# Reading the first 36 adjacency pieces in the operand stage of a four-layer graph network

**Trace summary.** One profiled execution on the slowest core, in us unless ns is written; L12 is line 12 of the kernel. 1 busy time (PEld: TensorE's weight loads), 2 busy tenths in 40 slices (PEclk: granted clock), 3 DMA queues, 4 the chain that ended last, 5 costly groups with the idle time before them and its releaser, 6 DMA issues. The chain is left out here.

```text
span 11453.8 us, 303826 instructions
## 1 busy us (share of the span) xinstructions
PE 9458.8 (83%) x112534; PEld 7072.6 (62%) x112904; DVE 9619.2 (84%) x10885; ACT 5038.3 (44%) x4193; POOL 3.2 (0%) x6
## 2 busy tenths in 40 slices
PE   1588888888908999999999999956999937888884
PEld 0588888888903444444444444426999927888883
DVE  3577777777968888888888888878999959999996
ACT  3555555554201111111111111107999928888883
POOL 0000000000000000000000000000000000000000
PEclk6899999999959999999999999978999969999997
DMA  6999999999432111111111111113333327777774
GB/s 214 320 288 283 284 286 286 286 284 262 107 124 63 33 32 34 34 33 33 33 34 33 34 34 33 34 56 133 101 100 100 101 101 147 152 153 153 152 153 116
DMA packets 1984010, 1498.81 MB, mean 131 GB/s; under 512 B 1675042, under 2 KB 1808674, under 8 KB 1948452
## 3 DMA queue, kind: packets, MB, share of 16 engines
q1 hardware_dynamic: 1956644, 1467.15, 50.5%
q10 hardware_dynamic: 26752, 23.54, 0.7%
HBM read 747.97 MB, written 338.69 MB: 95 GB/s over the span
## 5 line engine op out<-in xcount | busy, mean ns | idle before, releaser
L755 PE MATMUL p_rowv<-p_hot,p_parts 128*128 x16568 | 3789.5, 380 | 151.1 <-issue 72.9
L755 PEld LDWEIGHTS p_rowv<-p_hot,p_parts 128*128 128x128 bf16 x16920 | 1602.4, 98 | 2277.1 <-issue 494.2
L829 DVE TENSOR_TENSOR p_best<-p_rowv,p_best x2050 | 2509.2, 1224 | 313.3 <-PE p_rowv L755 238.2
L435 DVE SCALAR_TENSOR_TENSOR p_s_m<-p_s_negs,p_s_d,p_s_mask 128x1024 bf16<-128x1024 f32 x1536 | 1881.6, 1281 | 756.6 <-DMA p_s_mask<-maskn 642.8
L807 ACT CAST p_order<-p_count 128x512 bf16<-128x512 f32 x1032 | 579.6, 588 | 3684.9 <-PE p_count L746 3533.5
L471 PE MATMUL p_s_acc<-p_s_rhs,p_s_m 128*128 128x66 bf16 x49152 | 2164.4, 193 | 22.1 <-issue 22.1
L1208 PE MATMUL p_acc<-p_vals,p_wT 128*128 128x128 f32 x16384 | 2040.0, 279 | 0.0
L1208 PEld LDWEIGHTS p_acc<-p_vals,p_wT 128*128 128x128 f32 x16384 | 1950.4, 195 | 0.7
L471 PEld LDWEIGHTS p_s_acc<-p_s_rhs,p_s_m 128*128 128x128 bf16 x49152 | 1892.1, 97 | 24.2 <-issue 24.2
L820 DVE TENSOR_SCALAR p_hot<-p_order,p_turn 128x1024 bf16 x2820 | 1316.4, 481 | 215.6 <-issue 185.6
L466 PE MATMUL p_s_acc<-p_s_rhs,p_s_mask 128*128 128x132 bf16 x12288 | 1413.8, 223 | 0.0
(11 more groups left out here) (203 smaller groups left out, 4155.4 us busy)
## 6 DMA issues: line engine op xcount, KB each, us to landing
p_s_raw<-in_adj SPq DMA_DIRECT2D x256, 1024.0 KB, 6.6
p_neg<-negn SPq DMA_DIRECT2D x512, 512.0 KB, 4.1
maskn<-p_s_one SPq DMA_DIRECT2D x256, 512.0 KB, 8.5
negn<-p_s_neg SPq DMA_DIRECT2D x256, 512.0 KB, 9.4
p_s_rhs<-rhs SPq DMA_DIRECT2D x512, 214.0 KB, 3.5
p_s_negs<-rows SPq DMA_DIRECT2D x8, 2048.0 KB, 16.4
rhs<-p_o_r SPq DMA_DIRECT2D x4, 3168.0 KB, 10.4
sums<-p_s_st ACTq DMA_DIRECT2D x8, 1584.0 KB, 16.8
```

Source lines behind the costliest of these rows:

```text
L435: nc.vector.scalar_tensor_tensor(m1[:, k % 2, hd], negs[:, ch % 2, hd], hd_cols[:, bass.ds(i * STEPS + k, 1), hd:hd + 1].rearrange("p a c ...
L755: last = nc.tensor.matmul(rowv[:, bass.ds(s % ROWS, 1), h].rearrange("p a c -> p (a c)"), parts[:, part, pair * 2 + side], hot[:, side, ba ...
L829: nc.vector.tensor_tensor(cols_, rowv[:, bass.ds((s + ROWS - LAG) % ROWS, 1)].rearrange("p a h c -> p (a h c)"), cols_, ALU.max).then_inc( ...
```

**Starting point.**

| | before |
|---|---|
| median of 3 runs | 11429.62 us |
| profiled execution, its own time | 11455.58 us |
| its span | 11453.8 us |
| mean granted TensorE clock | 0.935 |
| PE, DVE, ACT busy | 83%, 84%, 44% |
| queue q1, share of 16 DMA engines | 50.5% |

**Computes.**

```python
h = (x @ W.T).reshape(n, H, HEAD_DIM)              # 4 heads of 32
e = e_src[:, None, :] + e_dst[None, :, :]          # from h * attn_src, h * attn_dst
e = jax.nn.leaky_relu(e, negative_slope=0.2)
e = jnp.where((adj == 0)[:, :, None], -jnp.inf, e)
out = jnp.einsum('ijh,jhd->ihd', softmax(e, axis=1), h)
x = layernorm(x + out)
# then: max over neighbours, a second attention, a third with a threshold; all use the same adj
```

**Patch.**

`operands0` now also loads, casts and stores pieces 0 to 35, through a ring of three buffers (raw, one, neg). ScalarE does the casts; the four exponentials stand in its order behind piece 10. The copies of the transposed x tiles move from ScalarE to VectorE, in a loop written out for this stage in place of `project`. SyncE's order interleaves the stage's own stores with the pieces: `which` behind piece 2, `ab0` and `d0_cols` behind 13, the scores by rows behind 14, and the four parts of `rhs0` behind 15, 18, 21 and 24. `read_and_sum0` begins with its first step and goes on from piece 36 with its ring of four.

```diff
@@ operands0
+        RING = 3
+        raw = sb("o_raw", [P, RING, PIECE], I32)
+        one = sb("o_one", [P, RING, PIECE], BF16)
+        neg = sb("o_neg", [P, RING, PIECE], BF16)
-            sp.wait_ge(which_ok, 2)
-            sp.dma_start(rhs0[:, :, R0W - T:], which[:]).then_inc(which_st, 16)
-            for n in range(T // QT):
+            def load(q):
+                if q >= RING:
+                    sp.wait_ge(cast_ok, (q - RING + 1) * 2)
+                sp.dma_start(raw[:, q % RING], part_of(adj_t, q)).then_inc(raw_in[q % RING], 16)
+            def store(q):
+                sp.wait_ge(cast_ok, q * 2 + 2)
+                sp.dma_start(part_of(maskn, q), one[:, q % RING]).then_inc(one_st[q % RING], 16)
+                sp.dma_start(part_of(negn, q), neg[:, q % RING]).then_inc(neg_st[q % RING], 16)
+            def store_rhs(n):
                 sp.wait_ge(r_ok, n + 1)
...
+            for q in range(RING - 1):
+                load(q)
+            for q in range(FIRST):
+                if q + RING - 1 < FIRST:
+                    load(q + RING - 1)
+                store(q)
+                if q == 2:
+                    sp.wait_ge(which_ok, 2)
+                    sp.dma_start(rhs0[:, :, R0W - T:], which[:]).then_inc(which_st, 16)
+                if q in (15, 18, 21, 24):
+                    store_rhs((q - 15) // 3)
+                if q == 13:
+                    sp.wait_ge(dcol_ok, 1)
+                    sp.wait_ge(e_ok, 4)
+                    sp.dma_start(ab0, e[:, 0:2]).then_inc(e_st, 16)
+                    sp.dma_start(d0_cols, dcol[:]).then_inc(e_st, 16)
+                if q == 14:
+                    sp.wait_ge(negs_cp, NTR)
...
         def _(act):
-            scalar(act)
-            act.wait_ge(z_ok, 1)
...
+            for q in range(FIRST):
+                r = q % RING
+                act.wait_ge(raw_in[r], (q // RING + 1) * 16)
+                if q >= RING:
+                    act.wait_ge(one_st[r], q // RING * 16)
+                    act.wait_ge(neg_st[r], q // RING * 16)
+                nc.scalar.copy(one[:, r], raw[:, r]).then_inc(cast_ok, 1)
+                nc.scalar.activation(neg[:, r], raw[:, r], ACT.Copy, bias=NEG, scale=-NEG).then_inc(cast_ok, 1)
+                if q == 10:
+                    act.wait_ge(z_ok, 1)
+                    nc.scalar.activation(e[:, 0], z[:, :, 0], ACT.Exp).then_inc(e_ok, 1)
...
         def _(dve):
-            vector(dve)
+            for n in range(T + 1):
+                if n < T:
+                    dve.wait_ge(pT_ready, n + 1)
+                    if n >= 2:
+                        dve.wait_ge(pH_ready, n - 1)
+                    nc.vector.tensor_copy(xT[:, n % 2], pT[:, n % 2, :P]).then_inc(xT_ready, 1)
+                if n:
+                    dve.wait_ge(pH_ready, n)
+                    nc.vector.tensor_copy(h[:, n - 1], pH[:, (n - 1) % 2, :P + 2 * HEADS]).then_inc(h_ready, 1)
@@ read_and_sum0
-            for q in range(RING - 1):
-                load(q)
+            step(0)
             sp.dma_start(hd_cols[:], d0_cols).then_inc(loaded, 16)
             scores(0)
-            for q in range(FIRST):
-                load(q + RING - 1)
-                store(q)
-            for g in range(STEPS - 1):
+            for g in range(1, STEPS - 1):
                 step(g)
+            for q in range(FIRST, FIRST + RING - 1):
+                load(q)
...
-            for q in range(FIRST):
-                if q < RING:
-                    act.wait_ge(raw_in[q], 16)
-                else:
-                    free(q % RING, q // RING * 16)
-                cast_one(q % RING)
-                cast_neg(q % RING)
+            for r in range(RING):
+                act.sem_inc(one_st[r], 16)
+                act.sem_inc(neg_st[r], 16)
```

More of the change, by code:

```diff
@@ L52, in build @@
     IDLE = 2
-    HB = T // 2
-    GB = 8 if HB % 8 == 0 else 4
-    NG = HB // GB
+    PIECE = N // 4
+    NPC = CT * 4
+    FIRST = NPC + 4
+    ALL = NC * NPC
     U0W = 3 * HEADS * HW
@@ L82, in build, with part_of @@
     maskn_rows = maskn.rearrange("t p n -> (t p) n")
+    adj_t = adj.rearrange("(t p) n -> t p n", p=P)
+    def part_of(a, q):
+        return a[q // 4, :, (q % 4) * PIECE:(q % 4 + 1) * PIECE]
     def tiles(a):
@@ L192, in operands0 @@
                                     "r_ok", "r_st", "e_st"))
+        RING = 3
+        raw = sb("o_raw", [P, RING, PIECE], I32)
+        one = sb("o_one", [P, RING, PIECE], BF16)
+        neg = sb("o_neg", [P, RING, PIECE], BF16)
+        xT = sb("o_xT", [P, 2, P], F32)
+        pT = ps("o_pT", [P, 2, SUB], F32)
+        pH = ps("o_pH", [P, 2, SUB], F32)
+        pT_ready, xT_ready, pH_ready, h_ready, cast_ok = (
+            sem("o_" + n) for n in ("pT_ready", "xT_ready", "pH_ready", "h_ready", "cast_ok"))
+        raw_in = [sem(f"o_ri{r}") for r in range(RING)]
+        neg_st = [sem(f"o_ns{r}") for r in range(RING)]
+        one_st = [sem(f"o_os{r}") for r in range(RING)]
         blk = block()
-        tensor, scalar, vector = project(blk, sem, ps, sb, "o", lambda t: X[:, t], Wx, P + 2 * HEADS, h, (loaded, 16 * 5), (w_ok, 1))
         TH = min(P, HEADS * T)
@@ L204, in _ @@
             sp.dma_start(sd[:, 1:2], dst0.rearrange("a h d -> (h d) a")).then_inc(loaded, 16)
-            sp.wait_ge(which_ok, 2)
-            sp.dma_start(rhs0[:, :, R0W - T:], which[:]).then_inc(which_st, 16)
-            for n in range(T // QT):
-                sp.wait_ge(r_ok, n + 1)
[L209 to L217, removed]
+            def load(q):
+                if q >= RING:
+                    sp.wait_ge(cast_ok, (q - RING + 1) * 2)
+                sp.dma_start(raw[:, q % RING], part_of(adj_t, q)).then_inc(raw_in[q % RING], 16)
@@ new lines, in store @@
+            def store(q):
[3 more added lines that the diff above has]
+            def store_rhs(n):
+                sp.wait_ge(r_ok, n + 1)
+                sp.dma_start(rhs0[:, n * QT:(n + 1) * QT, :R0W - T], r3[:].rearrange("p t k c -> p t (k c)")
+                             ).then_inc(r_st, 16)
@@ new lines, in _ @@
+            for q in range(RING - 1):
[16 more added lines that the diff above has]
+                    sp.wait_ge(negs_cp, NTR)
+                    rr = rows[0:HEADS].rearrange("h (t p) -> (h t) p", p=P)
+                    for n in range(NTR):
+                        sp.dma_start(rr[n * TH:(n + 1) * TH], negsT[:TH, n]).then_inc(rows_st, 16)
@@ L221, in _ @@
             sp.wait_ge(r_st, 16 * (T // QT))
+            for r in range(RING):
+                sp.wait_ge(one_st[r], FIRST // RING * 16)
+                sp.wait_ge(neg_st[r], FIRST // RING * 16)
         @blk.gpsimd
@@ L229, in _ @@
         def _(act):
-            scalar(act)
-            act.wait_ge(z_ok, 1)
[L232 to L237, removed]
+            for q in range(FIRST):
[9 more added lines that the diff above has]
+                    nc.scalar.activation(e[:, 0], z[:, :, 0], ACT.Exp).then_inc(e_ok, 1)
+                    act.wait_ge(z_ok, 2)
+                    nc.scalar.activation(e[:, 1], z[:, :, 1], ACT.Exp).then_inc(e_ok, 1)
+                    act.wait_ge(z_ok, 3)
+                    nc.scalar.activation(e[:, 2], z[:, :, 0], ACT.Exp).then_inc(e_ok, 1)
+                    nc.scalar.activation(e[:, 3], z[:, :, 0], ACT.Exp, scale=SLOPE).then_inc(e_ok, 1)
         @blk.vector
@@ L255, in _ @@
             nc.vector.tensor_copy(Wx[:, P:], pW[:, 1, :2 * HEADS]).then_inc(w_ok, 1)
-            vector(dve)
+            for n in range(T + 1):
[7 more added lines that the diff above has]
+                    nc.vector.tensor_copy(h[:, n - 1], pH[:, (n - 1) % 2, :P + 2 * HEADS]).then_inc(h_ready, 1)
+            dve.wait_ge(h_ready, T)
             s, d = h[:, :, P:P + HEADS], h[:, :, P + HEADS:]
@@ L299, in _ @@
             nc.tensor.matmul(pW[:, 1, :2 * HEADS], Wn[:], heads[:], start=True, stop=True).then_inc(w_mm, 1)
-            tensor(pe)
+            pe.wait_ge(w_ok, 1)
+            nc.tensor.transpose(pT[:, 0, :P], X[:, 0], ident[:]).then_inc(pT_ready, 1)
+            for n in range(T):
+                if n + 1 < T:
+                    if n:
+                        pe.wait_ge(xT_ready, n)
+                    nc.tensor.transpose(pT[:, (n + 1) % 2, :P], X[:, n + 1], ident[:]).then_inc(pT_ready, 1)
+                pe.wait_ge(xT_ready, n + 1)
+                if n >= 2:
+                    pe.wait_ge(h_ready, n - 1)
+                nc.tensor.matmul(pH[:, n % 2, :P + 2 * HEADS], xT[:, n % 2], Wx[:], start=True,
+                                 stop=True).then_inc(pH_ready, 1)
             pe.wait_ge(negs_ok, 1)
@@ L312, in read_and_sum0 @@
         RW = 3 * W2
-        PIECE = N // 4
-        NPC = CT * 4
-        LEAD = 4
         RING = 4
@@ L344, in read_and_sum0 @@
         blk = block()
-        adj_t = adj.rearrange("(t p) n -> t p n", p=P)
-        FIRST = NPC + LEAD
-        ALL = NC * NPC
         def piece_at(ch, j):
@@ L351, in piece_at @@
```

(20 more changed lines are left out.)

**Estimate beforehand.** Transfers were taken to bound the joined stage: 16 + 184 + 36 + 15 = 251 us, plus 12 for SyncE's waits and 10 of drain, near 273; VectorE near 290, 92 us saved. Predicted 11338 us, 8 in 10 between 11312 and 11368.

**Effect.** Run time went down by 0.74%.

| | before | after |
|---|---|---|
| median | 11430.03 us (11420.22 to 11430.43, 4 runs) | 11343.01 us (11339.14 to 11345.29, 4 runs) |
| ratio | | 0.9926, 95% interval 0.9908 to 0.9943 |
| profiled execution, its own time | 11455.58 us | 11343.28 us |
| span | 11453.8 us | 11341.5 us |
| VectorE's first masked operation | 381.70 us | 288.24 us |

The kernel is 87.0 us faster by the medians. The last two rows of the table take their times from the timelines; the first store of sums was issued at 738.87 us before and at 646.75 us after, 92.1 us earlier.

A forecast was written before the change was run, and what follows sets the result against it.

The forecast's parts named there:

- The main cause: Operand stage and first 36 pieces, run one behind the other: laying pieces under the stage saves 92 us.
- Transfer times add up: Joined stage: no bytes removed, so start 16, pieces 184, rhs stores 36 and `which` 15 us sum to 251 us.
- SyncE's waits, 12 us: Joined stage, pieces 15 to 24: in-order SyncE waits for VectorE's chain that builds r3, adding 12 us.
- The place of the exponentials: Joined stage: the exponentials sit behind the eleventh piece, near 93 us instead of 66 us.
- Drain and barrier: End of the joined stage: 10 us, after which the next stage starts near 273 us.
- The last step: Opening of next stage, near 273 us: scores (16.4 us to landing) and first mask fetched, VectorE starts near 290 us.
- The stage behind keeps its pace: Stage after the joined one: keeps its lead of 36 pieces and its pace; no size given.
- Ring of three, second copy on VectorE: Joined stage: three buffers should still cover a piece; VectorE's second copy per tile hides under the eleven pieces.
- the strongest way to the other side: Joined stage: r3's stores queue behind pieces, SyncE idles the ring, stages serialise again; near 11460 us, chance of slower 0.02.

**Why the time fell by 87 us.**

**The main cause, right.** The kernel is faster because the first 36 adjacency pieces are now transferred while the DMA engines used to stand idle in the operand stage. The forecast was that transfer times add up in the joined stage, so that filling this idle time, and not removing the length of either stage, is the gain. Before, the DMA share was 0.44 in the first 187 us, which leaves an estimated 0.56 * 187 = 105 us idle. With the pieces moved behind the operand stage's own stores again, and nothing else undone, the kernel took 11453.75 us beside 11453.16 us before: no gain. With the pieces in the operand stage, VectorE's first masked operation (the stage boundary) came 93.5 us earlier; with the four stores of rhs five pieces apart instead of three, 107.0 us earlier. Some of both is not the overlap: the boundary was 5.1 us earlier with the overlap undone as well. By the first store of sums, where that shrinks to 0.7 us, the two are 92.1 and 106.0 us earlier, the second being close to the idle time. What the pieces themselves took, 185 us, was never to be had, because their bytes still move.

**Transfer times add up: right; two terms too small.** The prediction counted 36 us for the four stores of rhs. With them five pieces apart, the cast behind each starts some 14 us after the one before instead of 5 (159.06 to 173.09 us), so 9 us each. For `which`, the 1 MB identity operand, it counted 15 us. Issued once more where nothing waited for it, it moved the boundary by 19.2 us, of which 1.9 us was there before it was issued: it costs about 17 us, 2 more than counted. And the 36 pieces were counted from 16 us, the first load, though their 184 us had been read from the first cast, which now starts at 21.30 us: 5 more. These two are the terms that were mis-sized. With them, and 10 us for SyncE's waits (below), the sum is 21 + 184 + 36 + 17 + 10 = 268 us, where the last cast ended. The Trainium skill, in DMA: Bandwidth & Descriptors, section Specifications, gives 512 bytes as the smallest transfer at line rate, with a read-modify-write below it. The trace agrees as to the cost: 1 MB in runs of 128 bytes moved at 63 GB/s at its slowest, where the pieces reach over 400. The read-modify-write itself no run shows, nor whether the length of the runs alone makes the cost.

**SyncE's waits, 12 us: the mechanism right, the size in part luck.** The prediction added 12 us for the in-order SyncE, which waits between the pieces for r3, the next part of rhs that VectorE builds. It gave no working for the 12. The waits came to 20.1 us, three times about 7. Storing rhs behind every fifth piece instead of every third removed them all and brought the boundary forward by 12.9 us and the time by 12.8 us (11342.93 to 11330.10 us). Of the 12.9 us, 2.9 were there before the first moved store, so the waits cost about 10 us. The DMA share alone would have said about 3 us: the rest goes with the slower rate behind each wait, 351 GB/s against 396 in the same 24 us. Why the rate is slower there stays open.

**The place of the exponentials: no lever.** They were forecast for 93 us and came at 92.45 us. With them behind piece 20, at 145.66 us, the boundary stayed at 288.08 us; with them behind piece 6 and the stores spread it was at 276.48 us, no better than with the stores spread alone (274.71 us).

**Drain and barrier: too long.** The last cast ended at 268.00 us where 263 had been worked out, and the next stage started 5.2 us behind it instead of 10. The two errors cancelled at 273 us. The last step has such a pair too: the scores were counted as issued when the stage starts and as landing 16.4 us later; they were issued at 276.35 us, 3.2 us into the stage, and landed 11.4 us later. That is luck in the sum, not accuracy in its terms.

**The stage behind keeps its pace: right.** From the first masked operation to the first store of sums it took 357.2 us before and 358.5 us after. The 87.0 us of the medians, and the 91.0 us when both kernels were run again, are a little less than the 93.5 and 94.1 us at the boundary. A difference of 3 to 7 us is within what the timed runs of one kernel spread (11420.22 to 11430.43 us before), and no run shows a cause for it.

**Ring of three, second copy on VectorE: right.** Undisturbed pieces are 5.1 us apart with three buffers, as with four. The projection, now with both copies on VectorE, was done by 60 us, some 30 us before the exponentials that read it, at 92.45 us.

The forecast of the strongest way to the other side, SyncE idling the ring until the stages serialise again (11460 us), didn't come about: its mechanism is there, but it costs about 10 us and not the whole overlap.

**What to carry to other kernels.**

When two stages are laid over each other, the gain to expect is the idle time of the resource that the moved work needs, here 105 us of DMA time and not the 185 us of the moved stage; estimate it first as (1 - share) * length. A store that waits for a slow producer should stand in an in-order queue as many pieces apart as the producer needs; otherwise it holds the loads behind it. Here one store of rhs followed the other by 25.5 us: 11.4 until the first had landed and r3 was free, and 14.0 of VectorE's work. SyncE stood waiting for 7 of them. Such waits are found in the list of what SyncE waited for and in GB/s, less in the DMA share. A boundary compared between two runs is worth checking at a point ahead of the edit: here 2 to 3 us of two differences were there before the edit could act.

**What the runs showed of the hardware.**

- A DMA share of 1.02 is not a rate. At that share the engines moved 351 GB/s for 24 us behind a wait, 417 in an undisturbed stretch; with 128-byte runs the share read 1.32 at 63 GB/s.
- At that share the rate also differs from run to run: from 60 to 94 us, in a stretch that is the same in both kernels, it was 372 GB/s in one and 407 in the other.
- One store of 1 MB in 128-byte runs costs about 17 us of the joined stage, six to seven times what 1 MB of a piece does (a piece is 1 MB in and 1 MB out in 5.1 us).
